# Second attention: the stores of staged score tiles issued from ScalarE, the last count halved and rounded on GpSimd

### What does this kernel compute?

```python
dots = einsum('bhid,bhjd->bhij', l2norm(q), l2norm(k)) * 10.0
dots = einsum('hg,bgij->bhij', W_pre_th, dots)      # mixes the heads
dots = where(causal, mask_value, dots)
vk   = top_k(dots, 64)[0][..., -1:]                 # the 64th largest of a row
dots = where(dots < vk, mask_value, dots)
attn = softmax(dots)
attn = einsum('hg,bgij->bhij', W_post_th, attn)     # mixes the heads again
out  = einsum('bhij,bhjd->bhid', attn, v)
```

### Which lines change?

ScalarE issues the two stores of a tile on its own queue, right behind the staging copy and after a wait for it; SyncE's list loses them. The last count is halved and rounded on GpSimd by three operations in place of one, the table of ranks goes from even numbers to 1, 2, 3 and so on, the sought count goes from 56 to 55, and three VectorE operations at the end of an entry check rows whose last count was odd.

```diff
-                link(nc.vector.tensor_scalar(ranks1[:], fcol[:, 0:24], 2.0, float(2 + 2 * (DH1 - IL)),
-                                             ALU.mult, ALU.add))
+                link(nc.vector.tensor_scalar(ranks1[:], fcol[:, 0:24], float(1 + DH1 - IL), None, ALU.add))
...
-            TARGET = 56.0
+            TARGET = 55.0
...
-                        def save(g, half, k):
-
-                            n = tiles_to(g, half, k)
-                            c0, c1 = keys_of(g)[k]
-                            sp.wait_ge(staged, n + 1)
-                            for a in range(2):
-                                sp.dma_start(dots_dram[g, 8 * half + a:8 * half + 8:2, :, c0:c1],
-                                             dstage[:, n % 2, a, 0:c1 - c0]).then_inc(slot_saved[n % 2], 16)
-
...
                             for g in range(AHEAD):
                                 fetch(g)
-                                for half in range(2):
-                                    for k in range(len(keys_of(g))):
-                                        save(g, half, k)
                             fetch(AHEAD)
                             read(0)
                             for i in range(-3, PR + 1):
...
-                                    for g, half, k in tiles_at(i):
-                                        save(g, half, k)
...
-                            nc.gpsimd.tensor_scalar(left[:, p, :], last[:, p, :], float(2 * TOPK - wide(p)), None,
-                                                    ALU.add).then_inc(left_ready, 1)
+                            link(nc.gpsimd.tensor_scalar(last[:, p, :], last[:, p, :], 2 * TOPK - wide(p) - 0.5, 0.5,
+                                                         ALU.add, ALU.mult))
+                            link(nc.gpsimd.tensor_scalar(left[:, p, :], last[:, p, :], ROUND, None, ALU.add))
+                            nc.gpsimd.tensor_scalar(left[:, p, :], left[:, p, :], ROUND, None, ALU.subtract
+                                                    ).then_inc(left_ready, 1)
...
                             nc.scalar.copy(dstage[:, n % 2, :, 0:c1 - c0], pa[:, n % 2, :, 0:c1 - c0]).then_inc(staged, 1)
+                            act.wait_ge(staged, n + 1)
+                            for a in range(2):
+                                act.dma_start(dots_dram[g, 8 * half + a:8 * half + 8:2, :, c0:c1],
+                                              dstage[:, n % 2, a, 0:c1 - c0]).then_inc(slot_saved[n % 2], 16)
...
+                        do(nc.vector.tensor_tensor(last[:, first:PR, :], last[:, first:PR, :], left[:, first:PR, :],
+                                                   ALU.is_gt))
+                        done()
+                        do(nc.vector.scalar_tensor_tensor(last[:, first:PR, :], kept[:, first:PR, :], 0.0,
+                                                          last[:, first:PR, :], ALU.is_le, ALU.mult))
+                        done()
+                        do(nc.vector.tensor_tensor(lowest[:, first:PR, :], lowest[:, first:PR, :], last[:, first:PR, :],
+                                                   ALU.max))
```

### What does the profiler show before the change?

The page is one execution under the profiler, slowest core; times in us unless marked ns, Lnnn a source line. Parts: engine busy times, 40 slices in busy tenths (PEclk is TensorE's granted clock), DMA queues, the critical chain, the costliest instruction groups (busy, mean ns, idle before and its releaser), DMA issues. The chain is left out here.

```text
span 3119.0 us, 54933 instructions
## 1 busy us (share of the span) xinstructions
PE 2218.3 (71%) x15932; PEld 1176.2 (38%) x15932; DVE 2021.3 (65%) x7925; ACT 1686.6 (54%) x3681; POOL 850.5 (27%) x3207
## 2 busy tenths in 40 slices
PE   2479968957777776766572998696666677777765
PEld 1223332234444444445340333412433444444454
DVE  4167723459888987878322774242888878878781
ACT  2147741225777877777220676222367768777761
POOL 2000000004655554534010000000056555544430
PEclk7779977955788888887785998687578879888878
DMA  2400011122333433431233000202223333434302
GB/s 71 71 11 0 0 29 27 61 62 71 93 95 107 112 112 104 123 97 32 92 71 47 1 1 2 55 7 71 69 69 103 101 92 110 117 111 120 96 4 99
DMA packets 192647, 211.85 MB, mean 68 GB/s; under 512 B 75992, under 2 KB 168296, under 8 KB 191848
## 3 DMA queue, kind: packets, MB, share of 16 engines
q1 hardware_dynamic: 192360, 208.52, 25.2%
HBM read 112.40 MB, written 95.94 MB: 67 GB/s over the span
## 5 line engine op out<-in xcount | busy, mean ns | idle before, releaser
L1473 PE MATMUL pc<-mix,ex 128*128 128x128 f32 (+2 forms) x2560 | 513.1, 344 | 452.0 <-ACT aT L1584 230.8
L1473 PEld LDWEIGHTS pc<-mix,ex 128*128 128x128 f32 (+2 forms) x2560 | 379.7, 219 | 691.9 <-DVE mix L1749 252.0
L626 DVE TENSOR_REDUCE mx<-sm 128x1 f32<-128x1024 f32 x256 | 306.9, 1219 | 188.5 <-PE sm L517 178.4
L1453 PE MATMUL pb<-dots,kron_pre 128*128 128x116 f32 (+40 forms) x784 | 376.4, 602 | 53.9 <-DMA dots<-dots_dram 52.1
L604 ACT ACTIVATE pt<-st 128x512 f32<-128x512 f32 x512 | 296.7, 602 | 171.3 <-PE st L532 164.9
L1547 ACT ACTIVATE junk<-xs,bound 128x212 bf16<-128x212 f32 (+44 forms) x416 | 336.4, 809 | 25.8 <-POOL bound L1351 25.6
L1584 ACT COPY aT<-pc 68x128 f32<-68x128 f32 (+4 forms) x704 | 233.0, 337 | 150.6 <-PE pc L1473 148.3
L517 PE MATMUL sm<-ksp,qsp 72*128 (+1 forms) x512 | 168.3, 414 | 122.4 <-DVEq L620 116.9
L1709 DVE MAX8 seg<-wk 128x8 f32<-128x26 f32 (+61 forms) x1664 | 243.4, 223 | 0.0
L1559 ACT ACTIVATE below<-xs,bound 128x212 bf16<-128x212 f32 (+25 forms) x208 | 168.3, 809 | 126.9 <-POOL bound L1351 100.5
L1529 ACT COPY dstage<-pa 128x72 f32<-128x72 f32 (+24 forms) x200 | 144.5, 725 | 164.2 <-PE pa L1434 161.9
(11 more groups left out here) (277 smaller groups left out, 3597.7 us busy)
## 6 DMA issues: line engine op xcount, KB each, us to landing
qT_dram<-qT SPq DMA_DIRECT2D x2, 4096.0 KB
qg<-qT_dram SPq DMA_DIRECT2D x64, 128.0 KB, 6.1
at_dram<-ostage SPq DMA_DIRECT2D x32, 256.0 KB, 6.6
mixed_out<-at_dram SPq DMA_DIRECT2D x16, 512.0 KB, 10.6
qsp<-qk_parts SPq DMA_DIRECT2D x36, 128.0 KB
ksp<-qk_parts SPq DMA_DIRECT2D x36, 128.0 KB
dots_dram<-dstage SPq DMA_DIRECT2D x16, 249.0 KB
dots_dram<-dstage SPq DMA_DIRECT2D x16, 241.0 KB
```

The lines of the kernel that those rows point to most:

```text
L626: ins = nc.vector.reduce_max(mx[:, side, qt:qt + 1], sm[:, qt % 2, :], AX_X)
L1453: mm = nc.tensor.matmul(pb[:, n % 2, 0:c1 - c0], kron_pre[:].rearrange("p h i -> p (h i)"), dots[:, t % 3, c0:c1], start=True, stop=not end)
L1473: mm = nc.tensor.matmul(pc[0:rows, b, m * P:(m + 1) * P], ex[:, p % 2, j, first_of[kb]:first_of[kb] + rows], mix[:, j, :], start=True, sto ...
```

### How long did it take before?

| | |
|---|---|
| measured, median of 3 | 3117.32 us (3103.26 to 3119.54) |
| profiled execution | 3120.7 us, span 3119.0 us |
| granted TensorE clock, mean | 0.805 |
| busy in the span | TensorE 71%, VectorE 65%, ScalarE 54%, GpSimd 27% |
| busy from 560 to 1470 us (second attention, first entry) | TensorE 651.46 us, VectorE 724.14 us, ScalarE 601.83 us, GpSimd 401.27 us |

### What did the forecast say?

The prediction took a ring of ScalarE's counts, GpSimd's bounds, VectorE's selection and TensorE's transposes as the limit, with no engine full. Its terms +58, -20, -3, 0 and +1 us sum to +36 us: 3153 us, between 3088 and 3215.

### Faster or slower?

The kernel now needs 2.6% more time.

The kernel became slower: 3188.57 us (3184.22 to 3192.45, 4 runs) against 3110.29 us for the kernel before (median of 4 runs, one more than in the table ahead), a ratio of 1.0255 with a 95% interval of 1.0214 to 1.0295, or +78 us.

The account below looks back on a forecast made before the run.

Parts of the forecast that it names:

- A store costs ScalarE's queue what it cost SyncE's, about 1.2 us for a tile: On ScalarE, two stores at SyncE's 558 ns each plus about 0.1 us wait for its own copy: 1.2 us per tile.
- The first tile's stores hide in the wait for the last bound, so they cost nothing: On ScalarE, a step's first tile stands ahead of the 2.18 us wait for the last bound and is mostly hidden there.
- Two thirds of 86 us, +58 us, for the further tiles: 72 further tiles at 1.2 us of ScalarE are 86 us; two thirds taken, as VectorE sometimes waits on other things: +58 us.
- 20 us back from the query loads, 3 us from the reads: SyncE's query loads no longer held behind waiting stores: -20 us, about 10 per entry; score reads gain a little: -3 us.
- GpSimd's rounding and the end checks: 0 and +1 us: GpSimd's two more operations, about 0.25 us each, behind the last count: 0 us; three short VectorE operations per entry: +1 us.
- The strongest way to faster: ScalarE's queue takes stores in far less than 558 ns, or ring slack swallows them: about 3092 us; chance of faster 0.22.

### Why the forecast had the direction right and half the size

Here a staged tile is a block of scores that ScalarE has copied for the store to DRAM, in two transfers. Half a group of queries has one such tile, the first, and from 516 keys on a second or third, the further tiles (36 in each of the two batch entries). The late steps are the stretch from GpSimd's first operation for the 29th pair to that for the 62nd, both entries together 1036.0 us before the change.

**Main cause.** The stores moved to ScalarE's queue are the whole loss, and most of it is ScalarE's in-order time straight ahead of the sampled counts, the counts that start a pair's search. A tile's two stores take ScalarE 1.33 us there (from 0.77 to 2.10 us between the staging copy and the next count), and GpSimd's bound, VectorE's count and TensorE's transposes follow in a ring. With the further tiles alone stored by ScalarE the late steps grew by 67.7 us, of the 90.3 us of the whole change, and the kernel took 3164.53 us. With all stores put back on SyncE and the rest of the change kept, the kernel took 3098.13 us, ratio 0.9983 (0.9946 to 1.0020) to the kernel before. With no store moved, a useless copy of 1.05 us behind only those tiles made it 3168.33 us, with 38.4 us more in the late steps; behind the first tiles it made it 3113.36 us, against 3107.5 us of the kernel before beside both.

**A store costs ScalarE's queue what it cost SyncE's, about 1.2 us for a tile.** Nearly right: 526 ns for each against 558 ns, but 1.33 us for a tile, as the wait for the own copy also loses the overlap of neighbouring instructions. The Trainium skill, DMA: Bandwidth & Descriptors, section Issuing engines are not separate DMA queues, calls the sequencer's time for a start usually small relative to the DMA; the trace agrees in that (about 0.5 us for a start against 4 to 9 us for a read to land). For an engine in the ring it was the larger matter.

**The first tile's stores hide in the wait for the last bound, so they cost nothing.** This is the step that failed most. It was right for ScalarE's time: 128 copies of 1.05 us at that place cost 4.6 us in the late steps, no more than two entries of one kernel differ by. It left out the transfers. With only the first tiles stored by ScalarE the kernel took 3165.21 us and the late steps grew by 67.6 us. There the stores ran beside the reads of scores, and TensorE waited 31.0 us for reads in the first entry instead of 9.3; behind one of these waits, 3.77 us, it did 192 products at 1.2 GHz, in 13.46 us instead of 8.02. In the changed kernel, where the further tiles are stored by ScalarE too, TensorE waited only 9.1 us for reads, and the first tiles added 22.6 us to the 67.7 us.

**Two thirds of 86 us, +58 us, for the further tiles.** The late steps grew by 67.7 us with the further tiles alone. The discount was about right: the 70 of these tiles that lie in the late steps cost 0.97 us each, about three quarters of the 1.33 us of delay. With both kinds of tile together it was 90.3 us, 32 us above the forecast: 10 us by this term and 22.6 us by the first tiles, put at nothing. In the changed kernel TensorE waited 127.1 us for ScalarE's copies in the first entry instead of 68.6. How the 22.6 us divide between ScalarE's time and late reads was not tried.

**20 us back from the query loads, 3 us from the reads.** The mechanism was right for the query loads, the size too high. TensorE's waits for them went from 15.7 to 6.0 us in the first entry, and GpSimd's first operation came after 8.47 us of idle time instead of 17.60. Two of these 9 us were lost again by the seventh pair, so that from the first query load up to there 14.3 us came back in both entries. The 3 us from the reads did not show: TensorE waited 9.1 us for them in the first entry instead of 9.3. The loss of the late steps less this gain, 90 - 14 = 76 us, is near the 78 us measured. The difference is not to be read closer than that: the time outside the late steps, median less late steps, fell from 2074.3 to 2062.3 us with the change, but with all stores put back, and the gain gone, it was 2064.0 us.

**GpSimd's rounding and the end checks: 0 and +1 us.** Right within what can be measured, by the kernel with the stores put back.

**The strongest way to faster**, a short issue on ScalarE or a ring with slack, did not happen: a start took ScalarE 526 ns, and the ring passed on about three quarters of the delay.

### What carries over to other kernels?

Before a DMA start goes to a computing engine, find what that engine does next and who waits for it. Here a microsecond of ScalarE's time ahead of a wait cost next to nothing. Ahead of an instruction that a ring of engines waits for, two starts and the wait for the tile just written delayed ScalarE by 1.33 us and cost about 1 us each time. And look what the store used to queue behind: on another queue it may run beside reads that the critical engine needs.

### What did the runs show that was not expected?

- With ScalarE issuing all stores, and the last tile's store deferred by about half a step, the late steps took 1221.4 us, 95 us more than in the changed kernel and 185 us more than before: a group's reads wait for its last tile, and TensorE waited 89.8 us for reads in the first entry.
- With only the first tiles stored by ScalarE, one step took 27.2 us instead of 18.0: TensorE waited 3.77 us for a read, and the 192 products behind it took 13.46 us at a granted clock of 0.50, against 8.02 us at 1.00. Another wait of 4.1 us in the same kernel left the clock at 0.88, so the wait alone does not tell what the clock will do.
- The two halves of the change do not add up: first tiles alone +67.6 us in the late steps, further tiles alone +67.7 us, both +90.3 us. In the changed kernel TensorE waited only 9.1 us for reads in the first entry. Probably the further tiles' stores slow the steps and so give the reads their time back; no run shows it by itself.
